# A graph kernel's gathers: one semaphore wait for every gather in place of one for five

**Trace summary.** The page is one execution under the profiler, slowest core; times in us unless marked ns, Lnnn a source line. Parts: engine busy times, 40 slices in busy tenths (PEclk is TensorE's granted clock), DMA queues, the critical chain, the costliest instruction groups (busy, mean ns, idle before and its releaser), DMA issues. The chain is left out here.

```text
span 4969.4 us, 73841 instructions
## 1 busy us (share of the span) xinstructions
PE 4561.2 (92%) x31379; PEld 1241.5 (25%) x12630; DVE 3881.7 (78%) x8600; ACT 1458.2 (29%) x1018; POOL 3396.0 (68%) x3133
## 2 busy tenths in 40 slices
PE   4899999999999999999999999999999999999997
PEld 1222222222222222222222222222222222222222
DVE  6687887778777787788777877778877788787787
ACT  4222332223322233222332233322332223322321
POOL 6676776767767776676666767767677677676760
PEclk9899999999999999999999999999999999999998
DMA  3111111111111111111111111111111111111110
GB/s 85 30 33 31 32 37 34 32 32 32 38 32 33 32 32 38 32 33 32 32 38 33 32 32 32 38 33 32 32 36 35 32 32 32 38 33 32 32 29 7
DMA packets 210291, 167.80 MB, mean 34 GB/s; under 512 B 124650, under 2 KB 193774, under 8 KB 210024
## 3 DMA queue, kind: packets, MB, share of 16 engines
q1 hardware_dynamic: 109798, 139.79, 9.0%
q0 software_dynamic: 100000, 25.80, 6.1%
q10 hardware_dynamic: 476, 2.01, 0.1%
HBM read 164.55 MB, written 2.81 MB: 34 GB/s over the span
## 5 line engine op out<-in xcount | busy, mean ns | idle before, releaser
L426 POOL DMA_INDIRECT x_src<-in_x_dram,src_i x3125 | 3391.0, 1085 | 1446.5 <-issue 875.0
L655 PE MATMUL ps_src<-hi_hot,spread_lo 128*128 128x392 bf16 x18750 | 4197.4, 332 | 57.3 <-issue 55.8
L650 PE MATMUL ps_src<-hi_hot,spread_lo 128*128 128x392 bf16 x6250 | 2071.5, 331 | 216.1 <-issue 105.7
L976 DVE TENSOR_SCALAR hi_hot<-col_h,hi_f,scale 128x1568 bf16<-128x1568 f16 x3125 | 2140.1, 700 | 146.9 <-remote 81.3
L650 PEld LDWEIGHTS ps_src<-hi_hot,spread_lo 128*128 128x128 f16 x6250 | 620.4, 99 | 1300.0 <-issue 965.9
L603 PEld LDWEIGHTS ps_w<-dst_hots,parts 128*102 128x102 bf16 x3125 | 392.7, 127 | 1015.6 <-issue 976.1
L592 PEld LDWEIGHTS ps_x<-xwin,nodes_mem 112*128 112x128 bf16 x3125 | 306.9, 99 | 1340.0 <-issue 1330.2
L592 PE MATMUL ps_x<-xwin,nodes_mem 112*128 112x48 bf16 x3125 | 586.0, 190 | 58.9 <-issue 38.9
L951 DVE TENSOR_TENSOR spread_lo<-spread_lo,halves 128x640 f16<-128x640 f16 x1250 | 596.9, 486 | 53.3 <-PE ps_src L655 39.2
L499 ACT CAST parts<-pay 128x425 bf16<-128x425 f32 x125 | 72.4, 579 | 1532.9 <-DVE pay L867 1370.3
L603 PE MATMUL ps_w<-dst_hots,parts 128*102 128x112 bf16 x3125 | 500.9, 214 | 13.7 <-issue 9.7
(11 more groups left out here) (114 smaller groups left out, 1151.4 us busy)
## 6 DMA issues: line engine op xcount, KB each, us to landing
rel_all<-rel_d SPq DMA_DIRECT2D x125, 800.0 KB
x_src<-in_x_dram,src_i POOLq DMA_INDIRECT x3125
a<-in_edge_attr_dram SPq DMA_DIRECT2D x125, 200.0 KB
a<-in_edge_attr_dram SPq DMA_DIRECT2D x125, 25.0 KB
src_i<-in_src_dram SPq DMA_DIRECT2D x125, 12.5 KB
dst_i<-in_dst_dram SPq DMA_DIRECT2D x125, 12.5 KB
xwin<-xparts_d SPq DMA_DIRECT2D x125, 10.5 KB
dst_sum<-in_dst_dram SPq DMA_DIRECT2D x1, 1400.0 KB
```

The lines of the kernel that those rows point to most:

```text
L426: nc.gpsimd.indirect_dma_start(x_src[:, b, j * F:(j + 1) * F], None, x[:, :], bass.IndirectOffsetOnAxis(ap=src_i[:, b, j:j + 1], axis=0)). ...
L650: return nc.tensor.matmul(out_bank, weights, moving, start=False, stop=stop)
L655: return nc.tensor.add_instruction(mybir.InstMatmult(name=nc.get_next_instruction_name(), engine=pe.engine, start_tensor_calc=False, stop_ ...
L976: v.tensor_scalar(hi_hot[:, slot(j), :], col_h[:, :], hi_f[:, b, j:j + 1], scale[:, b, j:j + 1], ALU.is_equal, ALU.mult).then_inc(hi_hot_r ...
```

**Old kernel.**

- device time, median of 3 runs: 4972.94 us (4966.62 to 4975.64)
- the profiled execution's own time: 4971.23 us
- span in its profile: 4969.4 us
- granted TensorE clock, mean: 0.978
- PE busy: 4561.2 us (92%)
- VectorE (DVE) busy: 3881.7 us (78%)
- GpSimd (POOL) busy: 3396.0 us (68%)
- ScalarE (ACT) busy: 1458.2 us (29%)

**Computes.**

```python
diff = (u[dst] - u[src]) * inv_dx[:, None]            # edges x 16
d1 = segment_sum(diff, dst, N) - segment_sum(diff, src, N)
S = segment_sum(slope_edge, dst, N)
u_next = u - dt_c * (u * d1 + g * S)
x = layernorm(x + u_next)
sums = segment_sum(edge_attr_16, dst, N); counts = segment_sum(ones, dst, N)
x = layernorm(x + sums / max(counts, 1))
```

**Patch.** Every paced gather waits for its own tile's count; before, the first of five waited and the other four followed without one. Each wait is followed by an increment of `gather_begun`, so there are more of those too. In the opening, the gathers of chunk 1 still wait at every fifth, on other semaphores; those of chunk 2 wait one by one on counts from LEAD + 1 to LEAD + 20, in place of LEAD + 4 to LEAD + 20 by fives.

```diff
                 for j in range(J):
-                    if pace is not None and j % GROUP == 0:
+                    if pace is not None:
                         pool.wait_ge(hi_hot_free, pace + j)
                         pool.sem_inc(gather_begun, 1)
-                    if first is not None and j % GROUP == 0 and first[j // GROUP] is not None:
-                        pool.wait_ge(*first[j // GROUP])
+                    if first is not None and first[j] is not None:
+                        pool.wait_ge(*first[j])
                         pool.sem_inc(gather_begun, 1)
...
-            AHEAD, GROUP = 10, 5
+            AHEAD = 10
...
-            gather(0, 1, first=[None, (pay_ready, 1), (parts_ready, 1), (spread_ready, 1), (hi_hot_free, LEAD + 1)])
-            gather(1, 0, first=[(hi_hot_free, LEAD + 4 * t) for t in range(1, 6)])
+            gather(0, 1, first=[[None, (pay_ready, 1), (part0_ready, 1), (parts_ready, 1), (spread_ready, 1)][j // 5] if j % 5 == 0 and j else None for j in range(J)])
+            gather(1, 0, first=[(hi_hot_free, LEAD + 1 + j * 4 // 5) for j in range(J)])
```

**Forecast.** The prediction took TensorE, 92% busy, to bound the kernel. From 4972.9 us it took 3.5 us for VectorE's shorter waits in the opening and 4 us for less bunching: 4965 us, range 4945 to 4985.

**Effect.** The kernel needs nearly the same time, 0.24% more.

| | before | after |
|---|---|---|
| device time, median of 28 runs each | 4970.96 us (4964.09 to 4978.57) | 4981.74 us (4969.56 to 5001.60) |
| ratio | 1 | 1.0024 (95% interval 1.0016 to 1.0032) |
| the profiled execution's own time, its span | 4971.23 us, 4969.4 us | 4976.30 us, 4974.4 us |
| instructions | 73841 | 78741 |
| PE busy | 4561.2 us | 4560.1 us |

What follows compares the result with a forecast made beforehand.

Steps and rivals of the forecast that it cites:

- shorter waits of GpSimd: Opening, chunks 1 and 2: GpSimd waits less for its gathers, so VectorE's waits for gathered rows shrink by 3.5 us.
- the wait of 2.65 us ahead of chunk 2: Opening: starting chunk 2 after tile 1 in place of tile 4 takes back most of GpSimd's 2.65 us wait.
- an added wait and increment at 0.1 us: Each gather on GpSimd: 1.37 us grows to 1.47 us, still under a tile's 1.59 us, so TensorE is not reached.
- The 4 us allowed for less bunching: Steady state: GpSimd issues the same gathers, only evenly; 4 us were taken off the time for this.
- The strongest way to the other side: Even gathers meet VectorE's one-hots more often; 1% is 21 us, about 4990 us; slower by over 0.2% had 0.19.

**Why the prediction was wrong.**

The prediction was 4965 us, 8 us under the 4972.9 us then known and 6 us under the later median of 4970.96 us. The measured 4981.74 us is 10.8 us over that median, though inside the predicted range of 4945 to 4985. The direction was wrong, and a loss of over 0.2%, which was measured, had been given a chance of 0.19. Each half of the change costs time by itself, about 10 us for the opening and 12 to 18 us for the loop, each against the kernel before on the same chip.

**The main cause in the opening: while GpSimd gathered without a pause, a semaphore that TensorE raises for VectorE came 19 us late.** (It is raised by the last matmul of a window sum; "count" stands for such a raise below.) The step that failed was that shorter waits of GpSimd simply bring the gathered rows sooner: 1.0 us less ahead of the eleventh gather of chunk 1, and chunk 2 begun after TensorE's first tile in place of its fourth, 3.5 us in all off VectorE's waits of 6.01 and 2.54 us. Both of these waits did go. But in the profile after, VectorE stood idle for 18.74 us before them, while GpSimd gathered from 51.9 to 77.1 us without a pause, and chunk 2's first gather began at 89.90 us in place of 81.72. The semaphore that VectorE waited for was raised at 80.33 us, though the matmul that raises it had begun at 60.98 us; before the change it was raised at 62.11 us. The opening changed alone took 1.0020 times the time before (1.0010 to 1.0029), 10 us. Pauses placed after 20 and after 15 gathers of chunk 1 let VectorE go on at 73.6 and 65.6 us in place of 80.4, each time 1.7 to 3.3 us after the last gather had ended; in a repeat of the changed kernel on another chip it went on at 76.9 us, 1.1 us before the pause. The fifth window sum was added at 240.6 to 247.2 us in four profiles with the old opening and at 249.1 to 252.2 us in three with the new one: means 242.9 and 251.1, 8 us apart. The rest of the 18 us was given back: the wait of 6.01 us had vanished, and a later stretch in which TensorE crawled had another place and size.

**The late counts are not new with the change.** In the kernel before, the "remote" waits of VectorE for a window sum make 269.7 us in 45 times, after it 345.4 us in 47. Even the opening of the kernel before has them: by the profile TensorE had worked through six tiles by 78.7 us, the fourth by 75.95, but three of its counts came at 80.93, 81.01 and 81.10 us, after GpSimd had paused at 79.07 us. They ended the wait of 2.65 us ahead of chunk 2, which the prediction took for a wait on the work of the fourth tile. Over the whole trace before, TensorE's counts for a tile came 200 times in a group of three or more, each within 0.12 us of the one before, and all 200 groups fell into stretches of over 1 us without a gather, which make up 11% of the time. (GpSimd is then often waiting for such a count itself.) Up to the late count in the opening, the only change in GpSimd's timeline is that the wait of 1.31 us, which had ended at 59.26 us, is gone. Putting that wait back alone wasn't tried. The length of a run of gathers does not decide alone: before the change 15 gathers followed one another from 59.3 to 79.1 us, and this first count came on time.

**The main cause in the loop: the added instructions on GpSimd.** The prediction had an added wait and increment at 0.1 us, 1.47 us a gather, under the 1.59 us of a tile, and concluded that nothing reaches TensorE. The gap between gathers did stay at 0.30 us, but the gathers themselves grew, from 1085 to 1101 ns. The loop changed alone took 1.0037 (1.0024 to 1.0050). With a wait and an increment for every gather but each gather released exactly as before it took 1.0031 (1.0020 to 1.0043); with increments alone 1.0028 (1.0013 to 1.0042). So it is the instructions, 12 to 18 us for 2,440 added pairs or increments, 5 to 7 ns each. These two kernels have 2,440 instructions more than before and the loop of the change 4,880; a price for the second half of them isn't resolved. Comparing sums of busy time was too coarse a test of slack: an undisturbed chunk takes TensorE some 35.1 us (25 tiles of 1.33 to 1.53 us, from the increments of `hi_hot_free` in the trace), and 25 gathers of 1.37 us take 34.2 us. In such chunks GpSimd is level with TensorE; the 1.59 us that the prediction used is a mean which holds the stalls. How the longer stream turns into TensorE's time, chunk by chunk, isn't shown.

**The 4 us allowed for less bunching** were not there: the fine release cost at best nothing beyond its instructions (1.0037 against 1.0031, intervals that overlap).

**The strongest way to the other side**, more collisions that slow VectorE's one-hots by 1%, did not happen: 695 ns after for 700 before. It was the gathers that slowed. Why they slowed isn't shown. The Trainium skill, "SBUF — State Buffer", section "Who interferes with whom", says that GpSimd shares a pair of SBUF ports with VectorE, and that descriptors made on GpSimd lack port time while VectorE holds it. The trace agrees so far: with VectorE idle from 61.7 to 80.4 us, gathers took 0.94 to 0.95 us, against a mean of 1.10.

**What stays open.** Why TensorE's counts come late while GpSimd gathers isn't known, nor whether the matmuls themselves finish late or only their counts: the ends of matmuls in the profile are modelled. That moving GpSimd's pause moved the count, and that the bursts fall into pauses, speaks for the gathers as the cause; the repeat in which the count came 1.1 us before the pause says that it isn't the whole story. A late load of code is the obvious rival. The Trainium skill, "Runtime: NRT & Kernel Launch", section "Instruction fetch mechanics", says that a sequencer fetches its next block of code through a DMA queue of its own; the DMA view of the profile after shows three packets on the two instruction queues from 60 to 81 us, but not for which engine. The last of them ended at 65.8 us and none is there from 66 to 84 us, so no packet of code came just ahead of VectorE's restart at 80.4 us; no run here shows that such a load was held up. The size of the loss also varies from chip to chip: 1.0024 in 28 runs of the first measurement and 1.0083 (1.0065 to 1.0100) in six runs on another chip, while the two halves measured singly would give 1.0057. Waits without increments weren't tried.

**What to carry to other kernels.**

Gathers issued back to back from GpSimd are not only load on their own engine: here counts from TensorE came up to 19 us late during a run of 20 gathers, and an engine that waited for one stood still. So look at what the other engines do in the stretch where a wait on GpSimd is taken away. Where a wait has no releaser by the profile, compare the time at which the semaphore was raised with the end of the instruction that raises it. Test the slack of an engine against the undisturbed period of its partner and not against the mean over the kernel. And a wait with its bookkeeping increment, repeated thousands of times on an engine level with the bottleneck, has a price even where it never waits; keep one for a group.

**What the runs showed of the hardware that was not expected.**

- VectorE waited 4.6, 11.5, 18.7 and 18.8 us for a count from TensorE whose matmul had ended by the profile, and went on 1.65, 2.35, 3.3 and 3.4 us after GpSimd's last gather; once, after 14.3 us, it went on 1.1 us ahead of that gather's end. The recorded raise of the semaphore came 0.1 us before the add each time.
- TensorE's counts came in bursts after GpSimd had paused: 80.93, 81.01 and 81.10 us after a pause from 79.07 us, and five from 148.00 to 148.34 us after one from 143.89 us, in the kernel before.
- In the same opening TensorE crawled, with one matmul about every 0.7 us and the clock granted at 0.50, the lower of its two levels, from 126 to 148 us before the change, while GpSimd gathered without a pause until 143.9 us.
- Increments on GpSimd that no one waits for cost 0.28% (0.13 to 0.42%) of the time, with gathers at 1092 ns beside 1080 to 1088 ns.
